# Macaron transformer block on 8 cores: more expert-1 work as split products, the last expert in plain fp32 by tile, and a new division between VectorE, ScalarE and GpSimd

## What was changed

- Stage one, pairs 2 and 3 (expert 1): the down products go from plain to split, with the values read from SBUF. VectorE makes hhi and hlo of both pairs, and also both halves of expert 1's down weights (`early_w2_hi`, `early_w2_lo`).
- Stage one, pair 14: from split to plain, so the whole last expert is plain. Its 8 products are done by token tile, tile 1 first, into two banks (`end_downs`), and `finish` follows by tile. The hi/lo halves of its down weights are no longer made.
- `residual` and `log_of_decay` move from ahead of pair 0 to ahead of pair 4 in VectorE's program.
- GpSimd adds experts 4 and 5 into facc (`late_gated`) in place of VectorE; its splits of expert 0 move behind the retrieval's row scales, which are now made by tile; one affine_select in place of two.
- The weight cast of expert 2 on ScalarE moves behind gate_exp; the cast DMAs of experts 0 and 1 are three quarters of what they were; the constants are set by VectorE; wvT*wo is computed ahead of the scores; `fold` goes tile by tile.

```diff
--- before.py
+++ after.py
@@ -51,20 +51,20 @@
 WHOLE, IN_BANK, IN_SBUF = range(3)
 WHOLE_UP = 4
 WHOLE_UPS = (WHOLE_UP, 1)
-MODE = ((WHOLE,) * WHOLE_UP + (IN_BANK,) * (NPAIR - 1 - WHOLE_UP) + (WHOLE,),
+MODE = ((WHOLE,) * PPE + (IN_SBUF,) * (WHOLE_UP - PPE) + (IN_BANK,) * (NPAIR - PPE - WHOLE_UP) + (WHOLE,) * PPE,
         (IN_SBUF,) * (NPAIR - PPE) + (WHOLE,) * PPE)
-HI_ON_DVE = ((4, 5, 6), (1, 4, 7, 10))
+HI_ON_DVE = ((2, 3, 4, 5, 6), (1, 4, 7, 10))
 SPLITS = [(k, p) for k in range(PHASES) for p in range(NPAIR) if MODE[k][p] != WHOLE]
 HIS_ACT = [(k, p) for k, p in SPLITS if p not in HI_ON_DVE[k]]
 HIS_DVE = [(k, p) for k, p in SPLITS if p in HI_ON_DVE[k]]
 KEPT = [(k, p) for k in range(PHASES) for p in range(NPAIR) if MODE[k][p] != IN_BANK]
 NF = 6
 
-W_HALF = PAIR * P
-CAST_AHEAD_OF_GATES = (2, 0)
-CASTS_AT = {0: ((2, 1),), 1: ((3, 0),), 2: ((3, 1), (4, 0)), 3: ((4, 1), (5, 0)), 4: ((5, 1),),
-            5: ((6, 0),), 6: ((6, 1),), 9: ((7, 0),), 10: ((7, 1),)}
+ON_POOL = (4, 5)
+CASTS_AT = {0: ((2, 0), (2, 1)), 1: ((3, 0),), 2: ((3, 1), (4, 0)), 3: ((4, 1), (5, 0)), 4: ((5, 1),),
+            5: ((6, 0),), 6: ((6, 1),), 9: ((7, 0),)}
 DMA_CASTS = (0, 1)
+EARLY_SPLIT = 1
 DPOW_AT = NPAIR - 1
 CASTS_AHEAD_OF = 7
 
...
@@ -257,6 +260,8 @@
 
         def down_of(k, p):
 
+            if k == 0 and p >= NPAIR - PPE:
+                return down_ready, NPAIR
             return down_ready, NPAIR * k + p + 1
 
         def slot_free(k, p):
...
@@ -469,6 +474,19 @@
                         last = pe.matmul(dst, w2hi[:, e, tile(d)], hlo[:, slot(k, p), cols], start=False, stop=(d == DQ - 1))
                 last.then_inc(down_ready, 1)
 
+            def end_downs():
+
+                e = NE - 1
+                pe.wait_ge(sum_done, e - 3)
+                for t in (1, 0):
+                    for d in range(DQ):
+                        p = NPAIR - PPE + d // PAIR
+                        if t == 1 and d % PAIR == 0:
+                            pe.wait_ge(relu_done, PAIR * (p + 1))
+                        cols = slice((d % PAIR) * SEQ + t * P, (d % PAIR) * SEQ + (t + 1) * P)
+                        last = pe.matmul(end_down_ps[t], wraw[:, e, 1, tile(d)], kept(0, p)[:, cols], start=(d == 0), stop=(d == DQ - 1))
+                    last.then_inc(down_ready, 1)
+
             def logits(k):
                 for t in range(TL):
                     last = pe.matmul(logit_ps[:, t * NE:(t + 1) * NE], zF[:, tile(t)], wg, start=True, stop=True)
@@ -486,13 +504,9 @@
                 for n, t in enumerate(ORDER):
                     pe.wait_ge(end_sum_done, n + 1)
                     pe.matmul(fold_ps[t], facc[:, tile(t)], half_ident[:, :], start=True, stop=False)
-                pe.matmul(center_ps[1], metric[:, :], facc[:, tile(1)], start=True, stop=False)
-
-                for n, t in enumerate(ORDER):
                     pe.wait_ge(end_gate_done, n + 1)
                     pe.matmul(fold_ps[t], end_gated[:, tile(t)], half_ident[:, :], start=False, stop=True).then_inc(fold_ready, 1)
-                    if t == 0:
-                        pe.matmul(center_ps[0], metric[:, :], facc[:, tile(0)], start=True, stop=False)
+                    pe.matmul(center_ps[t], metric[:, :], facc[:, tile(t)], start=True, stop=False)
                     pe.matmul(center_ps[t], metric[:, :], end_gated[:, tile(t)], start=False, stop=True
                               ).then_inc(centerT_ready, 1)
 
@@ -546,14 +560,15 @@
                 logits(k)
                 if k == 0:
                     pe.wait_ge(metric_done, 1)
-                for p in range(1, NPAIR + LAG):
+                for p in range(1, NPAIR + LAG - PPE):
                     if p < NPAIR:
                         up(k, p)
                     if p == GATES_T_AT[k]:
                         gates_T(k)
-                    if LAG <= p < LAG + NPAIR - k * PPE:
+                    if LAG <= p < LAG + NPAIR - PPE:
                         down(k, p - LAG)
                 if k == 0:
+                    end_downs()
                     fold()
                     retrieval()
             end_rows(1, range(DQ))
@@ -565,8 +580,7 @@
         def _(act):
             def cast_w_hi(e, n):
                 act.wait_ge(w_in[e], 16)
-                cols = slice(0, W_HALF if (e, n) == (NE - 1, 1) else HID)
-                act.copy(whi[:, e, n, cols], wraw[:, e, n, cols]).then_inc((w1hi_done, w2hi_done)[n][e], 1)
+                act.copy(whi[:, e, n, :], wraw[:, e, n, :]).then_inc((w1hi_done, w2hi_done)[n][e], 1)
 
             def inverse_std(n, i, t):
 
@@ -653,8 +667,6 @@
                 attention(k)
                 for p in range(NPAIR):
                     relu(k, p)
-                    if k == 0 and p == 0:
-                        cast_w_hi(*CAST_AHEAD_OF_GATES)
                     if p == 0:
                         gate_exp(k)
                     if (k, p) in HIS_ACT:
@@ -802,6 +814,16 @@
                 dve.wait_ge(low_logit_done, 1)
                 dve.tensor_tensor(log_decay, low_logit, log_one, ALU.subtract).then_inc(log_decay_done, 1)
 
+            def early_w2_hi():
+                e = EARLY_SPLIT
+                dve.wait_ge(w_in[e], 16)
+                dve.tensor_copy(w2hi[:, e, :], wraw[:, e, 1, :]).then_inc(w2hi_done[e], 1)
+
+            def early_w2_lo():
+                e = EARLY_SPLIT
+                dve.wait_ge(w2hi_done[e], 1)
+                dve.tensor_tensor(w2lo[:, e, :], wraw[:, e, 1, :], w2hi[:, e, :].bitcast(F32), ALU.subtract).then_inc(w2lo_done[e], 1)
+
             def hi(k, p):
                 dve.wait_ge(relu_done, PAIR * (NPAIR * k + p + 1))
                 if slot_free(k, p):
@@ -844,7 +866,8 @@
                 dve.wait_ge(down_ready, NPAIR * k + PPE * (e + 1))
                 if e % (NE // GATE_HALVES) == 0:
                     dve.wait_ge(gbc_in[e * GATE_HALVES // NE], 16 * (k + 1))
-                dve.scalar_tensor_tensor(out=gated[e % 4], in0=down_ps[e % 4][:, 0:SEQ],
+                dst = late_gated[:, ON_POOL.index(e), :] if k == 0 and e in ON_POOL else gated[e % 4]
+                dve.scalar_tensor_tensor(out=dst, in0=down_ps[e % 4][:, 0:SEQ],
                                          scalar=pcol[:, COL_B2 + e:COL_B2 + e + 1], in1=gbc[:, e, :],
                                          op0=ALU.add, op1=ALU.mult).then_inc(gate_done, 1)
 
@@ -877,10 +900,9 @@
 
             def finish():
                 e = NE - 1
-
-                dve.wait_ge(down_ready, NPAIR)
-                for t in (1, 0):
-                    dve.scalar_tensor_tensor(out=end_gated[:, tile(t)], in0=down_ps[e % 4][:, tile(t)],
+                for n, t in enumerate(ORDER):
+                    dve.wait_ge(down_ready, NPAIR - TL + n + 1)
+                    dve.scalar_tensor_tensor(out=end_gated[:, tile(t)], in0=end_down_ps[t],
                                              scalar=pcol[:, COL_B2 + e:COL_B2 + e + 1], in1=gbc[:, e, tile(t)],
                                              op0=ALU.add, op1=ALU.mult).then_inc(end_gate_done, 1)
 
@@ -920,21 +942,25 @@
                 def retrieved(i, t):
 
                     dve.wait_ge(r_ready, i + 1)
+                    dve.wait_ge(row_scale_done, i + 1)
                     dve.wait_ge(xc_done, i + 1)
                     dve.scalar_tensor_tensor(out=xs[:, t, :], in0=r_ps[t], scalar=rstd[:, 1, t:t + 1], in1=neg_xc[:, t, :],
                                              op0=ALU.mult, op1=ALU.subtract).then_inc(rx_done, 1)
 
-                dve.wait_ge(dmask_done, 2)
+                dve.wait_ge(dmask_done, 1)
                 for n in range(NR):
                     weighted(n)
-                dve.wait_ge(row_scale_done, 1)
                 retrieved(0, 1)
                 retrieved(1, 0)
                 dve.wait_ge(rx_done, 2)
                 dve.scalar_tensor_tensor(out=squares[:, 0, :], in0=xs[:, 0, :], scalar=1.0, in1=xs[:, 0, :],
                                          op0=ALU.mult, op1=ALU.mult, accum_out=sum_sq[:, 0:1]).then_inc(sq_done[0], 1)
 
+            dve.memset(ident, 1.0).then_inc(ones_set, 1)
             dve.memset(zeros[:, :].bitcast(F32), 0.0).then_inc(zeros_set, 1)
+            dve.memset(eps[:, :], EPS).then_inc(eps_set, 1)
+            dve.memset(mhalf[:, :], -0.5).then_inc(mhalf_set, 1)
+            dve.memset(euler[:, :], math.e).then_inc(euler_set, 1)
             for i, t in enumerate(ORDER):
                 dve.wait_ge(x_in[t], 16)
                 norm_stats(0, t)
@@ -950,11 +976,14 @@
                     split_z(1)
                 gate_shift(k)
                 if k == 0:
+                    early_w2_hi()
                     gate_sum(k)
                     gate_norm(k)
-                    residual()
-                    log_of_decay()
+                    early_w2_lo()
                 for p in range(NPAIR):
+                    if k == 0 and p == WHOLE_UP:
+                        residual()
+                        log_of_decay()
```

(66 more changed lines are left out.)

## What the kernel has to compute

```python
x = x + 0.5 * ffn(layernorm(x))        # stage one (k = 0)
x = x + retrieval(layernorm(x))        # decay-weighted scores, no softmax
x = x + 0.5 * ffn(layernorm(x))        # stage two (k = 1), same weights

def ffn(x):
    q, k, v = x @ Wq + bq, x @ Wk + bk, x @ Wv + bv
    x = x + softmax(q @ k.T / sqrt(128)) @ v @ Wo + bo
    gates = softmax(x @ Wg + bg)                       # 8 experts, all computed
    hmid = relu(x @ W1[e] + b1[e])                     # 128 -> 512
    eout = hmid @ W2[e] + b2[e]                        # 512 -> 128
    return x + sum_e gates[e] * eout[e]
```

## Baseline

| | |
|---|---|
| median of 3 runs | 77.57 us (77.51 to 77.61) |
| profiled execution, its own time | 77.69 us |
| its span, slowest core | 75.9 us (all cores 75.3 to 75.9) |
| granted TensorE clock, all cores | 1.000 |
| TensorE busy | 71.7 us, 94% |
| VectorE busy | 53.6 us, 71% |
| ScalarE busy | 52.9 us, 70% |
| GpSimd busy | 27.0 us, 36% |

### Profiler output for the unedited kernel

The page is one execution under the profiler, slowest core; times in us unless marked ns, Lnnn a source line. Parts: engine busy times, 40 slices in busy tenths (PEclk is TensorE's granted clock), DMA queues, the critical chain, the costliest instruction groups (busy, mean ns, idle before and its releaser), DMA issues.

```text
span 75.9 us, 1586 instructions; the slowest of 8 cores (75.3 to 75.9 us)
## 1 busy us (share of the span) xinstructions
PE 71.7 (94%) x531; PEld 66.0 (87%) x531; DVE 53.6 (71%) x144; ACT 52.9 (70%) x139; POOL 27.0 (36%) x39
## 2 busy tenths in 40 slices
PE   5999999999999999998999999899999999999960
PEld 2388988879999999996988997799999999999950
DVE  1257578590099598999778677777757689999960
ACT  0562653999999999999244638149999999995000
POOL 6223000299999998299354560000000000000000
DMA  0999899996019917920000000000004810000002
GB/s 3 166 198 205 274 328 358 309 334 272 4 50 186 359 66 211 272 78 0 0 0 0 0 0 0 0 9 0 0 4 164 337 52 9 0 0 4 0 0 69
DMA packets 3207, 8.20 MB, mean 108 GB/s; under 512 B 496, under 2 KB 1408, under 8 KB 3200
## 3 DMA queue, kind: packets, MB, share of 16 engines
q1 hardware_dynamic: 2480, 6.90, 30.4%
q0 software_dynamic: 288, 1.05, 5.0%
q10 hardware_dynamic: 432, 0.16, 0.8%
HBM read 7.96 MB, written 0.15 MB: 107 GB/s over the span
## 4 chain that ended last, share of the span: by engine, by line
PE 84%; DVE 8%; issue 4%; ACT 1%; DVEq 0%; ACTq 0%
PE up_ps L415 8%; PE up_ps L416 7%; PE up_ps L421 7%; PE down_ps L469 7%; PE up_ps L402 7%; PE down_ps L466 6%; PE down_ps L465 6%; PE down_ps L453 6%; PE up_ps L531 4%; PE up_ps L309 3%; PE down_ps L339 3%; DVE down_ps L847 2%; PE up_ps L374 2%; DVE hlo L817 2%; PE down_ps L359 2%
## 5 line engine op out<-in xcount | busy, mean ns | idle before, releaser
L993 POOL TENSOR_TENSOR wlo<-wraw,whi 128x512 fp32r<-128x512 f32 (+1 forms) x16 | 19.6, 1257 | 9.5 <-ACT whi L569 7.8
L630 ACT ACTIVATE hF<-up_ps,pcol 128x256 f32<-128x256 f32 x42 | 17.3, 474 | 3.0 <-PE up_ps L402 2.5
L415 PE MATMUL up_ps<-zhi,wlo 128*128 128x256 f32 x54 | 15.9, 294 | 0.0
L416 PE MATMUL up_ps<-zhi,whi 128*128 128x256 f32 x54 | 15.0, 278 | 0.0
L421 PE MATMUL up_ps<-zlo,whi 128*128 128x256 f32 x54 | 14.9, 277 | 0.0
L469 PE MATMUL down_ps<-hlo,whi 128*128 128x256 f32 x50 | 14.4, 288 | 0.3 <-DVE hlo L817 0.2
L465 PE MATMUL down_ps<-hhi,wlo 128*128 128x256 f32 x50 | 14.0, 281 | 0.0
L466 PE MATMUL down_ps<-hhi,whi 128*128 128x256 f32 x50 | 14.0, 280 | 0.0
L817 DVE TENSOR_TENSOR hlo<-hF,hhi 128x512 fp32r<-128x512 f32 x14 | 9.7, 689 | 2.9 <-ACT hhi L637 1.6
L415 PEld LDWEIGHTS up_ps<-zhi,wlo 128*128 128x128 f32 x54 | 10.2, 188 | 0.2
L416 PEld LDWEIGHTS up_ps<-zhi,whi 128*128 128x128 f32 x54 | 10.1, 188 | 0.1
(11 more groups left out here) (166 smaller groups left out, 127.6 us busy)
## 6 DMA issues: line engine op xcount, KB each, us to landing
wraw<-experts SPq DMA_DIRECT2D x8, 512.0 KB, 10.1
gbc<-gate_rows SPq DMA_DIRECT2D x4, 512.0 KB, 5.4
whi<-experts POOLq DMA_DIRECT2D x2, 512.0 KB, 5.5
shp<-decay_shapes SPq DMA_DIRECT2D x1, 192.0 KB, 6.2
wattn<-attn_weights SPq DMA_DIRECT2D x1, 132.0 KB, 3.9
wattn<-attn_weights SPq DMA_DIRECT2D x1, 128.0 KB, 3.7
xs<-x_rows SPq DMA_DIRECT2D x1, 64.0 KB, 2.4
xs<-x_rows ACTq DMA_DIRECT2D x1, 64.0 KB, 2.6
```

The source lines that it names most:

```text
L415: pe.matmul(dst, w1lo[:, e, tile(d)], zhi[:, :], start=True, stop=False)
L416: pe.matmul(dst, w1hi[:, e, tile(d)], zhi[:, :], start=False, stop=False)
L630: act.activation(h, up, ACT.Relu, bias=pcol[:, COL_B1 + n:COL_B1 + n + 1]).then_inc(relu_done, 1)
L993: pool.tensor_tensor(wlo[:, e, n, cols], wraw[:, e, n, cols], whi[:, e, n, cols].bitcast(F32), ALU.subtract).then_inc((w1lo_done, w2lo_don ...
```

## Timing with the edit

The edit cost 4.9% of the run time.

The changed kernel takes 81.42 us (81.24 to 81.51, 3 runs) against 77.57: ratio 1.0492, 95% interval 1.0468 to 1.0516. It is 3.85 us slower. In the profiled execution the spans of the eight cores are 78.2 to 79.7 us.

A forecast was written before the change was run, and what follows sets the result against it. It took TensorE to set the pace in stage one's expert block, with ScalarE and VectorE's freeing of up banks behind it. TensorE's -0.7 plus a bank wait of +1.8 gave +1.1 us: 78.7 us, range 76.6 to 80.8.

The forecast's parts named there:

- the delay ahead of pair 8: Stage one, VectorE: work ahead of pair 4's hi comes 1.9 us late; the bank wait grows by about 1.8 us.
- VectorE waits for GpSimd's splits: Stage one: VectorE's new operations out of SBUF may each wait for GpSimd's back-to-back 1.25 us splits, costing 1.9 to 5 us.
- how long: Pairs 2, 3 and log_decay, ahead of pair 4's hi: 1.9 to 5 us late; 1.9 taken, hi and lo as one.
- what TensorE gains otherwise, 0.5 to 0.8 us: Stage one's expert block: net -0.5 to -0.8 us on TensorE, if VectorE keeps up; counted as -0.7.
- the two waits for hlo near the end of the block: TensorE near 34.8 and 36.0 us: waits of together 0.67 us should go, as ScalarE loses 0.4 + 0.6 us of casts.
- the 0.7 of the sum: TensorE's net gain in stage one's expert block, given as -0.5 to -0.8 us and entered as -0.7.
- the 0.33 us of the two split pairs: Two pairs become split, -0.33 us on TensorE, but ahead of the 22.41 us gate and mostly absorbed there.
- its other terms: Stage one, TensorE: plain pair 14 and last expert in 128-column tiles, +0.2 us; the two hlo waits gone, 0.67 us.
- The sum: Whole kernel: -0.7 us from TensorE's gain plus 1.8 from the longer bank wait, net +1.1 us.

## Afterwards

### Why the prediction was right about the direction and too small by 2.7 us

The prediction gave 78.7 us, at most 80.8; the time was 81.42. It had the mechanism of the loss. Two steps failed: the delay ahead of pair 8 was put at 1.9 us and measured 2.98, and the fall of TensorE's clock behind the new wait was put at nothing and cost 1.3 us of the time. With the wait filled and no fall the time was 80.1 us, within the range.

**Main cause, shown from both sides.** (hi is VectorE's cast to hhi, lo its subtraction to hlo.) VectorE's casts and subtractions for pairs 2 and 3 had all operands in SBUF, and so did GpSimd's weight splits, which ran back to back. Each VectorE operation waited for the split under way: in the changed kernel the four took 0.81, 1.66, 1.51 and 1.67 us against 0.43 and 0.69 free, and log_of_decay 0.90 against 0.15, 4.2 us of waiting in one chain. About 1.0 us of it cost nothing, as VectorE was idle 0.61 us ahead of pair 3's hi and 0.39 ahead of pair 4's when the operations did not wait (GpSimd's splits cut to 16 columns). Pair 4's lo came 2.98 us late, and pair 8's up products, which need its bank, started at 25.39 us in place of 22.41. With pairs 2 and 3 read from PSUM by the same VectorE operations the time was 1.0036 of the old one; with GpSimd's splits cut to 16 columns and VectorE untouched, 0.9981 (there pair 4's wait for GpSimd's first split was gone as well); the changed kernel stands at 1.0492.

The Trainium skill, page "SBUF — State Buffer", section "SBUF: two separate sides", calls the pair of SBUF ports that the two engines share "an exclusive lock, not a bandwidth split", taken by whoever starts first and held for the whole instruction; it names VectorE operations in a two-port mode, such as an fp32 copy within SBUF, and those with two SBUF inputs against a GpSimd operation that reads SBUF. The traces agree: an operation on a single column lasted 0.90 us, to 23.92, and GpSimd's split ended at 23.90; the cast within SBUF took 1.51 us in place of 0.43; and VectorE's subtraction, when it was first, stretched GpSimd's split to 1.69 us from 1.29. The same page, section "Who interferes with whom", frees an operation with at most one SBUF input outside those modes; here the subtraction with its value in PSUM took 0.69 us amid the splits.

**Step: VectorE waits for GpSimd's splits.** Right, and read before the change from two tiny operations that lasted 0.90 and 0.97 us and ended as a split ended.

**Step: how long.** This failed. The prediction gave 1.9 to 5 us of delay at pair 4 and took the lowest, on the assumption that a hi and its lo run as one. They do not: lo waits on hi's semaphore, and each lo began its own wait of about 1.0 us, as GpSimd's next split had got in between. With every operation waiting by itself the delay measured was 2.98 us, and pair 8 started 2.98 us later where the prediction counted 1.8.

**Step left out: the clock.** The prediction put nothing down for it. After the wait of 1.84 us ahead of pair 8 the granted clock fell, on six of the eight cores of the profiled execution, to 0.50 (1.2 in place of 2.4 GHz) for 3.4 us. The row of the stretch 27 to 30 us of the profiled core, and of core 4, which had the same wait and no fall (length, busy us of TensorE, its weight loads, VectorE, ScalarE and GpSimd with counts, then the clock, DMA share and GB/s):

```profile
...
27.00:30.00 3.00, 3.00 (x16) 3.00 (x15) 2.93 (x7) 2.39 (x6) 2.99 (x4) 0.50 0.02 5
...
```

```profile
...
27.00:30.00 3.00, 3.00 (x28) 3.00 (x28) 2.93 (x6) 2.94 (x8) 2.99 (x4) 1.00 0.04 14
...
```

TensorE got through 16 products on the one and 28 on the other. Core 4's timeline from pair 8 to the last expert and the fold:

```profile
...
25.58 0.36 PE L420 MATMUL up_ps<-zhi,wlo 128*128 128x256 f32 x1 [1.84 <-DVE hlo L839]
...
38.23 1.05 PE L487 MATMUL down_ps<-hF,wraw 128*128 128x128 f32 x8
...
40.01 0.39 PE L506 MATMUL down_ps<-half_ident,facc 128*128 128x128 f32 x2
...
```

Core 4 needed 38.23 - 25.58 = 12.65 us for the stretch that took the profiled core 39.60 - 25.39 = 14.21: 1.56 us. With the wait filled by products of zeros the clock stayed at 0.996 or above, pair 8 started no earlier, and the kernel was 1.3 us faster. The Trainium skill, page "TensorE: Matmul & The Clock Gate", Part 1, describes the gate as one that activity opens, with half rate as its resting state; the filled wait agrees, at 0.996 or above. With a wait of 0.68 us there (log_of_decay moved back ahead of pair 0) the mean clock was 0.997 or above. Why two cores kept the full clock after the same wait of 1.84 us stays open.

**Step: what TensorE gains otherwise, 0.5 to 0.8 us.** Half right. From pair 8 to the end of the expert block the old kernel took 37.56 - 22.41 = 15.15 us, core 4 of the changed one 40.01 - 25.58 = 14.43: 0.72 less, so the two waits for hlo near the end of the block did go. That this meets the 0.7 of the sum is partly luck: the prediction called the 0.33 us of the two split pairs absorbed, and its other terms give 0.20 - 0.67 = -0.47. Before the change each of the two waits also made the product behind it start 0.11 us late, so together they cost 0.90 and not 0.67. But ahead of pair 8 a part is lost again. VectorE's early subtraction for expert 1 held up GpSimd's first split, so that pair 4 started at 16.67 in place of 16.24. With pairs 2 and 3 plain again pair 8 started 0.38 us later than in the old kernel (22.79), and the time was 1.0020 of the old one. With the two pairs read from PSUM it was no use to lift that hold-up: VectorE's subtraction for expert 1 held back until relu of pair 1, pair 4 started 0.35 us earlier, but pair 8, which waits for pair 4's lo behind log_of_decay, did not, and the time was 1.0017 of the old one against 1.0036, within the noise.

**Step: the two split pairs' 0.33 us are absorbed ahead of pair 8.** Right: with pairs 2 and 3 split out of PSUM or plain, the last expert ended within 0.06 us.

**The sum.** Predicted -0.7 + 1.8 = +1.1. Measured on TensorE: +2.98 to pair 8, +1.56 by the clock, -0.72 behind pair 8: +3.82, against +3.85 in the time. The last two are parted by core 4's 14.43 us; the kernel with the filled wait, which took 14.41 for the same stretch, bears that out.

**Open.** With pairs 2 and 3 in PSUM or plain the longest core's span was no longer than the old kernel's (means of 75.8 and 75.7 against 75.8), yet the time was 0.2 to 0.3 us longer; the time beyond the span was 2.0 us against 1.7. With GpSimd's splits cut to 16 columns the span was 0.7 us shorter than the old kernel's and 2.3 us lay beyond it. No run tells what lies in it.

### What to carry to other kernels

Before work is moved to VectorE, look at what GpSimd does in those microseconds: here VectorE's idle time was free only for operations that took their value from PSUM (0.69 us each amid the splits), not for those with all operands in SBUF. A tiny operation that lasts far too long and ends as another engine's operation ends shows such a conflict before the change; count one wait for every operation behind a semaphore, not one for the group. And when a sum gives TensorE a new wait of one or two microseconds, price the clock as well.

### What the hardware showed that was not expected

- The clock's fall differed between cores of one run: the same wait of 1.84 us (and 0.45 some 2 us earlier) brought it on six cores and not on two; in the other two executions it came on seven.
- A source in PSUM made the cast slower by itself (0.69 against 0.42 us for 512 columns) and the kernel faster by 3.5 us.
- The slowdown went both ways: ten GpSimd splits took 14.13 us in place of 12.49, without TensorE waiting for more than the first.
